# Expert weights carried with the rows, rows turned two tiles ahead, and nine norm roots by Newton's iteration on VectorE

## The chip, the cores and the metric

One Trainium2 chip, one core. The metric is the device time of one execution in microseconds (us), the median of the runs shown. Engines: PE (TensorE), DVE (VectorE), ACT (ScalarE), POOL (GpSimd), SP (SyncE, which issues plain DMAs).

## The reference, cut to what matters

```python
# x: [4, 1024, 128]; T = 4096 tokens, D = 128, E = 8 experts, FF = 512, top 2
v = causal_conv(x, ema_kernel(delta, alpha, beta, gamma)) + x * omega
x = layernorm(x + silu(v), eps=1e-5)                 # first norm
logits = x @ router_w.T + router_b
topk_vals, topk_idx = top_k(logits, 2)
topk_w = softmax(topk_vals)
out = 0
for e in range(8):
    cw = sum(where(topk_idx == e, topk_w, 0))
    out = out + (gelu(x @ w1[e].T + b1[e]) @ w2[e].T + b2[e]) * cw
h = layernorm(x + layernorm(out + x, eps=1e-12) * ln_w + ln_b, eps=1e-5)
```

The last line is short for two norms behind each other: one inside the expert block with `ln_w` and `ln_b`, then a residual and one without weights.

## The kernel before, in words

The 4096 tokens are 16 chunks of 256 (CH) or 32 tiles of 128. Three parts run one into the other.

*The routing chain, one chunk a after the other.* DVE scans the two moving averages (`scans`, L720). For the first seven chunks (HEAD = 7) PE sums them, later chunks do it on ACT and DVE (`scale_h1`, `mix_v`). ACT takes tanh, DVE forms s (`mix_s`), PE turns it to token-major and centres it (`turn_s`, L582, into bank_s), ACT squares (`squares`, L457, into ss), POOL takes the root as a power of -0.5 (L419, into rs_a), and DVE scales: logits (L748) and normed rows x2 (L750) in `norm`. Per batch of 2 or 4 tiles (11 batches, BATCHES), DVE picks the two best experts (`choose`), PE counts them (`count`), DVE adds the counts to running bases and so gets the row numbers in DRAM (`place`, L782), and at six batches it appends to the list of expert tiles (`append`). `append_rest` makes the rest of the list. Small steps there are linked: each waits for the one before (`link`).

*The expert tiles.* POOL scatters each tile of normed rows twice, once per chosen expert, into slots_in in DRAM (`scatter`, L400): 64 indirect DMAs. A row is 128 values and one integer that says where its answer goes. 71 slots (NSLOT) of 128 rows each are then worked off in order. SP loads the expert's w1 (L317) and the rows (L325), three slots ahead, w1 in a ring of five. PE turns the rows (`turn_x`, L616), ACT moves them to xT_sb (`move_x`, L478, two buffers), PE multiplies by w1 (`up`, L624), ACT takes gelu (L485), PE multiplies by w2 (`down`, L633, L635), ACT copies the answer (`move_y`, L493), POOL scatters it (`answer`, L409) into answers in DRAM. In PE's program a slot is up(n), turn_x(n + 1), down(n - 1), then perhaps a count or a turn_s. ACT's is move_x(n + 1), gelu(n), move_y(n - 1), then perhaps steps of the chain. Slots 0 to 40 are released in phases, as batches have been scattered; slots from 41 on need all 64 scatters. SP also clears the tail of each expert's rows (`clear_tail`, L306, eight DMAs), which needs the end of the routing.

*The closing part, 16 chunks.* SP gathers a chunk's answers (`load_y`, L334). The first gathers need answers 0 to 48. DVE's `close(j)` adds them, each times its weight, to x2 (L921, L926, four instructions), ACT squares (L501), POOL takes both norms' roots in one power (L429, into rs_d), DVE forms nmr, u and zl (L931, L939, L945) and the second norm's statistics, ACT writes the result (L471), and SP stores it. The weights come from one tanh over all tiles on ACT (at slot 36, `WTS_AT`) and two instructions on DVE (`weights`).

*What sets the order.* Every engine works in its program's order. Which step of the chain stands at which slot is written down in tables: S_AT (PE's turn_s), Q_AT (squares), H_AT, T_AT, X_AT (ACT), C_AT (PE's counts), T0_AT (tail clears), Y_AT, Z_AT, R_AT, O_AT (closing part). POOL's order is one list: all 64 scatters in order, with `A_AT` placing root a ahead of scatter A_AT[a], `EARLY` placing answers ahead of scatters, and `P_AT` placing closing roots behind answers.

## Time and profile before

| | us |
|---|---|
| median of 3 runs | 254.57 (253.44 to 255.09) |
| profiled execution, its own time | 254.04 |
| its span in the profile | 252.3 |
| mean granted PE clock | 0.917 of full speed |

| engine | busy us | share of the span | instructions |
|---|---|---|---|
| PE | 192.8 | 76% | 1549 |
| DVE | 143.3 | 57% | 652 |
| ACT | 158.8 | 63% | 642 |
| POOL | 169.4 | 67% | 192 |

Times in the rows are counted from the start of the span. A busy share is a mean over the three parts; which engine sets the pace has to be read part by part.

### The profile page before, as it was taken

The page shows a single profiled execution, that of the slowest core. Times are in us where ns is not written, and L with a number is a line of the kernel's source. Part 1 is how long each engine was busy: PE and PEld are TensorE (multiplying, and loading weights), DVE is VectorE, ACT ScalarE, POOL GpSimd, SP SyncE. Part 2 cuts the span into 40 slices and gives each one's busy share as a digit, 9 for nine tenths or more (in the row PEclk, how much of TensorE's full clock was granted, in tenths as well). Part 3 has the DMA queues.
Part 4 walks back from the last instruction along what each step waited for, and adds up shares of the span by engine and source line. Part 5 has one row for each costly group of instructions (what it writes and reads, how often), then busy time and mean ns, then how long its engine had stood idle before and what let it go on. Part 6 is the DMA issues. An engine that isn't in the chain of part 4 may idle for free.

```text
span 252.3 us, 6294 instructions
## 1 busy us (share of the span) xinstructions
PE 192.8 (76%) x1549; PEld 181.3 (72%) x1549; DVE 143.3 (57%) x652; ACT 158.8 (63%) x642; POOL 169.4 (67%) x192
## 2 busy tenths in 40 slices
PE   2997927979999759989389999999969988940000
PEld 1886917869999749989379989999959877830000
DVE  5689999559666766420593000000077898889820
ACT  3254352299987666577347666777759998964420
POOL 7137857857788878777877777777747767874220
PEclk9999985799999997999979999999999999995555
DMA  4905754446776474766168878777589899633110
GB/s 114 376 34 129 209 160 116 119 126 177 185 216 182 122 212 116 182 176 178 52 193 226 225 219 257 221 219 230 168 271 293 258 281 308 200 117 95 42 42 0
DMA packets 37373, 44.44 MB, mean 176 GB/s; under 512 B 5603, under 2 KB 25323, under 8 KB 37083
## 3 DMA queue, kind: packets, MB, share of 16 engines
q1 hardware_dynamic: 33019, 35.16, 50.9%
q0 software_dynamic: 4320, 8.89, 10.0%
q8 instruction: 14, 0.23, 0.4%
q14 instruction: 20, 0.16, 0.2%
HBM read 31.99 MB, written 12.04 MB: 175 GB/s over the span
## 4 chain that ended last, share of the span: by engine, by line
PE 25%; DMA 16%; DVE 16%; issue 14%; POOL 10%; ACT 8%; SPq 6%; POOLq 1%; ACTq 0%; DVEq 0%
PE bank_z L624 10%; PE bank_y L633 9%; DMA answers<-y_sb,xs 7%; POOL answers L409 6%; DMA xs<-slots_in 5%; DMA x_sb<-in_xT 4%; ACT gt L485 3%; POOL rs_d L429 2%; PE bank_z L602 2%; DVE h L720 2%; POOL slots_in L400 2%; PE bank_x L616 2%; SPq L259 1%; PE bank_s L582 1%; SPq L317 1%
## 5 line engine op out<-in xcount | busy, mean ns | idle before, releaser
L624 PE MATMUL bank_z<-xT_sb,w_now 128*128 128x128 f32 x568 | 80.6, 286 | 7.1 <-ACT xT_sb L478 6.9
L409 POOL DMA_INDIRECT answers<-y_sb,xs x71 | 70.2, 989 | 20.3 <-issue 13.8
L485 ACT ACTIVATE gt<-bank_z,w_now 128x128 f32<-128x128 f32 x284 | 81.3, 382 | 0.1
L633 PE MATMUL bank_y<-w,gt 128*128 x568 | 78.8, 283 | 2.1 <-ACT gt L485 2.1
L400 POOL DMA_INDIRECT slots_in<-xw,slots x64 | 64.1, 1002 | 21.0 <-issue 16.9
L624 PEld LDWEIGHTS bank_z<-xT_sb,w_now 128*128 128x128 f32 x568 | 70.3, 195 | 10.5 <-ACT xT_sb L478 9.6
L633 PEld LDWEIGHTS bank_y<-w,gt 128*128 128x128 f32 x568 | 70.6, 195 | 5.3 <-issue 3.5
L478 ACT ACTIVATE xT_sb<-bank_x 128x128 f32<-128x128 f32 x71 | 19.9, 280 | 37.1 <-PE bank_x L616 36.9
L921 DVE SCALAR_TENSOR_TENSOR z<-yg,wts,xw 128x128 f32<-128x128 f32 x32 | 10.0, 349 | 39.2 <-DMA yg<-answers 37.7
L429 POOL TENSOR_TENSOR rs_d<-ve_d,power 128x4 f32<-128x4 f32 x17 | 18.5, 1089 | 19.2 <-DVE ve_d L959 14.4
L493 ACT ACTIVATE y_sb<-bank_y 128x128 f32<-128x128 f32 x71 | 21.9, 308 | 1.8 <-PE bank_y L635 1.8
L616 PE MATMUL bank_x<-ident,xs 128*128 128x128 f32 x71 | 20.0, 281 | 3.6 <-DMA xs<-slots_in 3.6
L471 ACT ACTIVATE o_sb<-u,nmr,rs_d 128x128 f32<-128x128 f32 x32 | 14.4, 512 | 11.0 <-DVE nmr L931 11.0
L419 POOL TENSOR_TENSOR rs_a<-ss,power 128x2 f32<-128x2 f32 x16 | 11.6, 724 | 12.3 <-ACT sq L457 12.0
L582 PE MATMUL bank_s<-cr,s 128*128 128x136 f32 x64 | 12.4, 300 | 7.2 <-DVE s L736 5.4
L720 DVE TENSOR_TENSOR_SCAN h<-q,h,x_sb 128x256 f32<-128x256 f32 x24 | 16.7, 737 | 0.4 <-PE bank_y L570 0.3
L635 PE MATMUL bank_y<-b_rows,ones 128*128 x71 | 15.7, 221 | 0.0
L582 PEld LDWEIGHTS bank_s<-cr,s 128*128 128x128 f32 x64 | 9.5, 198 | 7.7 <-DVE s L736 5.8
L748 DVE SCALAR_TENSOR_TENSOR logit<-bank_s,rs_a,row_sb 128x8 f32<-128x8 f32 x32 | 5.7, 218 | 14.4 <-POOL rs_a L419 14.4
L457 ACT ACTIVATE sq<-bank_s 128x129 f32<-128x129 f32 x32 | 8.7, 286 | 8.0 <-PE bank_s L582 7.7
L616 PEld LDWEIGHTS bank_x<-ident,xs 128*128 128x128 f32 x71 | 10.3, 145 | 4.2 <-DMA xs<-slots_in 4.2
L501 ACT ACTIVATE sqz<-z 128x129 f32<-128x129 f32 x32 | 9.9, 322 | 1.8 <-DVE z L926 1.7
(139 smaller groups left out, 249.1 us busy)
## 6 DMA issues: line engine op xcount, KB each, us to landing
w_now<-in_w1b SPq DMA_DIRECT2D x71, 258.0 KB
xs<-slots_in SPq DMA_DIRECT2D x71, 64.5 KB
yg<-answers SPq DMA_DIRECT2D x16, 256.0 KB, 3.3
xb<-in_w2n SPq DMA_DIRECT2D x2, 1024.0 KB, 8.2
...
answers<-y_sb,xs POOLq DMA_INDIRECT x71
slots_in<-xw,slots POOLq DMA_INDIRECT x64, 3.4
```

Source lines behind the costliest of these rows:

```text
L400: pool.indirect_dma_start(out=xs_dram, out_offset=bass.IndirectOffsetOnAxis(ap=slots[:, top, t:t + 1], axis=0), in_=xw[top][:, t, :], in_o ...
L409: pool.indirect_dma_start(out=y_dram, out_offset=bass.IndirectOffsetOnAxis(ap=xs[n % XR][:].bitcast(i32)[:, D:D + 1], axis=0), in_=y_sb[n ...
L429: pool.tensor_tensor(rs_d[d % 2][:], ve_d[d % 2][:], power[:], ALU.pow).then_inc(drs_ready, 1)
L478: act.activation(xT_sb[n % 2][:], bank_x[:, n % 4 * P:(n % 4 + 1) * P], ACT.Copy).then_inc(xT_moved, 1)
L485: last = act.activation(gt[n % 2][:, cols], bank_z[n % 2][:, cols], ACT.Gelu, bias=w1_now[n % WR][:, FF + c:FF + c + 1])
L493: act.activation(y_sb[n % YR][:], bank_y[n % 2][:, 0:D], ACT.Copy).then_inc(y_moved, 1)
L582: last = pe.matmul(tiles_s[a % 2][:, i, 1:SW], s[a % 2][:, i * P:(i + 1) * P], cr[:], start=a >= HEAD, stop=True)
L616: pe.transpose(bank_x[:, n % 4 * P:(n % 4 + 1) * P], xs[n % XR][:, 0:D], ident[:]).then_inc(xsT_ready, 1)
L624: last = pe.matmul(bank_z[n % 2][:, cols], w1_now[n % WR][:, cols], xT_sb[n % 2][:], start=True, stop=True)
L633: pe.matmul(yb, gt[n % 2][:, c * P:(c + 1) * P], w2[:, bass.ds(e + c * P, P)], start=(c == 0), stop=False)
L635: pe.matmul(yb, ones[:], b2_rows[:, bass.ds(e, D)], start=False, stop=True).then_inc(y_ready, 1)
L720: dve.tensor_tensor_scan(h[a % 2][:, n, :], q[:, n:n + 1].to_broadcast([P, CH]), xc, first, ALU.mult, ALU.add).then_inc(ready, 1)
```

## The change

Three edits and new tables.

1. *Weights travel with the rows.* A row gets a second extra value (W = D + 2): its expert weight. DVE forms the difference of the two best logits in `choose`, ACT's new `gate(b)` (tanh, then two small copies into xw's last column) writes the weights per batch, and POOL's first scatter of a batch also waits for it. `move_y` multiplies the answer by the weight that came with its row, and `close` adds the two answers without weights (two instructions in place of four). `weights()` and the one tanh go.
2. *Rows turned two tiles ahead.* `turn_x(n + 2)` and `move_x(n + 2)` in slot n in place of n + 1, with three xT_sb buffers; gelu(n) stands ahead of move_x in ACT's slot.
3. *Nine roots on DVE.* `norm(a)` for a of 7 to 15 no longer waits for POOL's power but for ACT's squares, and takes the root itself: a first guess from the bits, three Newton steps of three instructions, all linked.

```diff
-W = D + 1
+W = D + 2
...
-S_AT = {7: 0, 8: 3, 9: 6, 10: 9, 11: 13, 12: 15, 13: 17, 14: 20, 15: 22}
-Q_AT = {7: 1, 8: 3, 9: 7, 10: 9, 11: 13, 12: 15, 13: 17, 14: 21, 15: 21}
-H_AT = {9: 1, 10: 1, 11: 4, 12: 8, 13: 11, 14: 13, 15: 15}
-T_AT = {8: 1, 9: 4, 10: 5, 11: 11, 12: 12, 13: 14, 14: 16, 15: 18}
-X_AT = {6: 6, 7: 6, 8: 9, 9: 13, 10: 13, 11: 17, 12: 17, 13: 26, 14: 28, 15: 28}
-C_AT = {5: 4, 6: 12, 7: 17, 8: 21, 9: 28, 10: 28}
-WTS_AT = 36
+S_AT = {7: 0, 8: 5, 9: 6, 10: 11, 11: 13, 12: 16, 13: 20, 14: 23, 15: 26}
+Q_AT = {7: 0, 8: 5, 9: 6, 10: 11, 11: 14, 12: 15, 13: 20, 14: 23, 15: 26}
+H_AT = {9: 0, 10: 2, 11: 6, 12: 9, 13: 13, 14: 15, 15: 20}
+T_AT = {8: 0, 9: 1, 10: 8, 11: 10, 12: 14, 13: 18, 14: 19, 15: 22}
+X_AT = {6: 4, 7: 7, 8: 12, 9: 15, 10: 15, 11: 18, 12: 24, 13: 26, 14: 28, 15: 31}
+G_AT = {5: 4, 6: 12, 7: 17, 8: 23, 9: 28, 10: 29}
+C_AT = {5: 4, 6: 12, 7: 18, 8: 24, 9: 27, 10: 29}
...
-T0_AT = [27, 32, 32, 33, 35, 35, 35, 36]
+T0_AT = [31, 32, 32, 32, 33, 36, 36, 36]
...
-A_AT = [0, 0, 1, 6, 8, 10, 18, 22, 24, 27, 31, 33, 36, 40, 47, 55]
-EARLY = {22: [0, 1], 24: [2, 3], 25: [4, 5], 30: [6], 31: [7, 8], 32: [9], 35: [10], 36: [11], 37: [12], 52: [13, 14], 56: [15], 57: [16], 61: [17], 63: [18, 19]}
+A_AT = [0, 0, 0, 5, 9, 11, 16]
+EARLY = {23: [0], 24: [1, 2, 3], 27: [4], 29: [5], 30: [6, 7, 8], 31: [9], 32: [10], 33: [11], 36: [12], 38: [13, 14, 15, 16], 40: [17, 18], 45: [19], 55: [20], 63: [21, 22, 23]}
...
             def scatter(b, k):
                 if k == 0:
                     pool.wait_ge(slots_ready, b + 1)
+                    pool.wait_ge(gate_ready, b + 1)
...
+            def gate(b):
+
+                act.wait_ge(rd_ready, b + 1)
+                tiles = slice(MB[b] - BATCHES[b], MB[b])
+                act.activation(rth[:, tiles], rd[:, tiles], ACT.Tanh, scale=0.5).then_inc(rth_ready, 1)
+                act.wait_ge(rth_ready, b + 1)
+                for top, half in ((0, 0.5), (1, -0.5)):
+                    last = act.activation(xw[top][:, tiles, D + 1], rth[:, tiles], ACT.Copy, scale=half, bias=0.5)
+                last.then_inc(gate_ready, 1)
...
-                at_least(act, z_ready, n - 1)
-                act.activation(xT_sb[n % 2][:], bank_x[:, n % 4 * P:(n % 4 + 1) * P], ACT.Copy).then_inc(xT_moved, 1)
+                at_least(act, z_ready, n - 2)
+                act.activation(xT_sb[n % 3][:], bank_x[:, n % 4 * P:(n % 4 + 1) * P], ACT.Copy).then_inc(xT_moved, 1)
...
-                act.activation(y_sb[n % YR][:], bank_y[n % 2][:, 0:D], ACT.Copy).then_inc(y_moved, 1)
+                act.activation(y_sb[n % YR][:], bank_y[n % 2][:, 0:D], ACT.Copy, scale=xs[n % XR][:, D + 1:W]).then_inc(y_moved, 1)
...
             move_x(0)
+            move_x(1)
             for n in range(NSLOT):
-                if n + 1 < NSLOT:
-                    move_x(n + 1)
                 gelu(n)
+                if n + 2 < NSLOT:
+                    move_x(n + 2)
...
                 up(n)
                 e_of[n] = expert(n)
-                if n + 1 < NSLOT:
-                    turn_x(n + 1)
+                if n + 2 < NSLOT:
+                    turn_x(n + 2)
...
+            def root(y, x):
+
+                link(dve.tensor_scalar(y.bitcast(i32), x.bitcast(i32), -0.5, ROOT, ALU.mult, ALU.add))
+                for step in range(3):
+                    link(dve.tensor_tensor(half[:], y, y, ALU.mult))
+                    link(dve.scalar_tensor_tensor(half[:], x, -0.5, half[:], ALU.mult, ALU.mult))
+                    last = dve.scalar_tensor_tensor(y, half[:], 1.5, y, ALU.add, ALU.mult)
+                    if step < 2:
+                        link(last)
+                last.then_inc(root_ready, 1)
...
             def norm(a):
-                dve.wait_ge(rs_ready, a + 1)
+                if a < HEAD:
+                    dve.wait_ge(rs_ready, a + 1)
+                else:
+                    dve.wait_ge(ss_ready, a + 1)
+                    root(rs_a[:, a % 2, :], ss[:, a % 2, :])
...
-                    for k in range(2):
-                        last = dve.scalar_tensor_tensor(z[:, k, 0:D], src[2 * k], w[k][0], x2[:, 2 * j + k, 0:D],
-                                                        ALU.mult, ALU.add)
-                    last.then_inc(za_ready, 1)
+                    dve.tensor_tensor(z[:, :, 0:D], yg[j % GR][:, :, 0, :], x2[:, 2 * j:2 * j + 2, 0:D], ALU.add)\
+                        .then_inc(za_ready, 1)
                     dve.wait_ge(za_ready, j + 1)
-                    for k in range(2):
-                        last = dve.scalar_tensor_tensor(z[:, k, 0:D], src[2 * k + 1], w[k][1], z[:, k, 0:D],
-                                                        ALU.mult, ALU.add)
-                    last.then_inc(z_done, 1)
+                    dve.tensor_tensor(z[:, :, 0:D], yg[j % GR][:, :, 1, :], z[:, :, 0:D], ALU.add).then_inc(z_done, 1)
```

Y_AT, Z_AT, R_AT, O_AT and P_AT of the closing part move by up to three slots either way; the first gathers stay at slot 53.

## Rows read from the trace of the kernel before

**Rows 1.** Chain of waits: start us, us, what; four places of the span
```profile
core 0 of [0], span 252.3 us
...
144.15 3.71 DMA xs<-slots_in
...
177.81 2.82 DMA answers<-y_sb,xs
...
182.54 4.69 DMA xs<-slots_in
```

**Rows 2.** Timeline of POOL: start us, us, instruction [idle before <-what ended it]
```profile
54.70 0.72 POOL L419 TENSOR_TENSOR rs_a<-ss,power 128x2 f32<-128x2 f32 x1 [2.51 <-ACT sq L457]
...
98.21 0.96 POOL L400 DMA_INDIRECT slots_in<-xw,slots  x1 [0.30 <-issue]
...
101.46 0.96 POOL L400 DMA_INDIRECT slots_in<-xw,slots  x1 [0.30 <-issue]
...
139.87 0.96 POOL L400 DMA_INDIRECT slots_in<-xw,slots  x1 [0.31 <-issue]
...
176.55 0.96 POOL L409 DMA_INDIRECT answers<-y_sb,xs  x1 [0.30 <-issue]
```

**Rows 3.** Groups of POOL, 17.4 to 177: busy us, mean ns | idle before, releasers
```profile
L400 POOL DMA_INDIRECT slots_in<-xw,slots x64 | 64.1, 1002 | 21.0 <-issue 16.9 <-DVE slots L782 3.2 <-ACT xw L464 0.9
L409 POOL DMA_INDIRECT answers<-y_sb,xs x49 | 48.2, 984 | 14.5 <-issue 9.0 <-ACT y_sb L493 2.7 <-DMA answers<-y_sb,xs 2.7
L419 POOL TENSOR_TENSOR rs_a<-ss,power 128x2 f32<-128x2 f32 x14 | 10.2, 726 | 4.7 <-ACT sq L457 4.4
```

**Rows 4.** Timeline of PE: a count, ups of slots 42 and 43, turn of slot 46
```profile
124.86 0.19 PE L594 MATMUL bank_r<-both,before 128*128 128x24 bf16 x1 [4.19 <-DVE both L766]
...
155.93 1.11 PE L624 MATMUL bank_z<-xT_sb,w_now 128*128 128x128 f32 x8
...
157.94 1.11 PE L624 MATMUL bank_z<-xT_sb,w_now 128*128 128x128 f32 x8
...
162.89 0.27 PE L616 MATMUL bank_x<-ident,xs 128*128 128x128 f32 x1
```

**Rows 5.** Waits of DVE, 55 to 130: us in total, times, longest us
```profile
DVE spos L775 <- PE bank_r L596: 15.4, 5, 9.3
DVE logit L748 <- POOL rs_a L419: 11.1, 5, 3.7
```

**Rows 6.** Timeline of DVE in the closing loop
```profile
226.63 0.16 DVE L931 SCALAR_TENSOR_TENSOR nmr<-mv_d,rs_d 128x2 f32<-128x2 f32 x1 [0.29 <-POOL rs_d L429]
...
228.78 0.62 DVE L921 SCALAR_TENSOR_TENSOR z<-yg,wts,xw 128x128 f32<-128x128 f32 x2
...
230.07 0.16 DVE L931 SCALAR_TENSOR_TENSOR nmr<-mv_d,rs_d 128x2 f32<-128x2 f32 x1
...
230.96 0.42 DVE L945 TENSOR_TENSOR zl<-z,row_sb 128x256 f32<-128x256 f32 x1
```

**Rows 7.** Timeline of POOL in the closing loop, the same round
```profile
228.93 1.10 POOL L429 TENSOR_TENSOR rs_d<-ve_d,power 128x4 f32<-128x4 f32 x1 [1.09 <-DVE ve_d L959]
```

**Rows 8.** Timeline of DVE: links of a list, the last batch's row numbers
```profile
79.68 0.17 DVE L788 TENSOR_SCALAR F<-F 128x8 f32<-128x8 f32 x1
...
80.96 0.26 DVE L805 SCALAR_TENSOR_TENSOR fits<-acc,place_n,dv 128x40 f32<-128x40 f32 x1
...
125.70 0.19 DVE L782 TENSOR_REDUCE slots<-prod 128x4 int32<-128x32 f32 x1
```

**Rows 9.** Groups of ACT, 200 to 220: busy us, mean ns | idle before
```profile
L501 ACT ACTIVATION_READ_ACCUMULATOR sqz<-z 128x1 f32 x12 | 2.5, 211 | 0.0
```

**Rows 10.** Windows: us, busy of PE, PEld, DVE, ACT, POOL, clock, DMA share
```profile
17.40:139.00 121.60, 100.66 (x815) 95.85 (x815) 80.80 (x377) 75.42 (x304) 93.13 (x97) 0.93 0.59 160
```

**Rows 11.** Timeline of SP: the load of slot 46's rows
```profile
157.21 0.33 SPq L325 DMA_DIRECT2D xs<-slots_in  x1
```

**Rows 12.** The page, DMA issues: count, median us from issue to landing
```profile
slots_in<-xw,slots POOLq DMA_INDIRECT x64, 3.4
```

58 lines of the change are left out of this document (34 added, 24 removed).

## The prediction

> **What bounds the kernel now.** I read the chain of waits first, then POOL's groups and timeline, then PE, SP and VectorE in the middle, and last the closing loop. Below, slot n is one expert tile: turn(n) on PE, its move to SBUF on ScalarE, up(n), gelu(n), down(n), the answer's copy, and answer n, which POOL scatters.
>
> In the chain the first thing to see is the start of the closing part: answers land at 177.81 + 2.82 = 180.63, and the expert rows whose load stands behind the gathers on SP take 4.69 us to land [rows 1]. The first gather needs answers 0 to 48, and POOL issues answer 48 at 176.55 [rows 2]. So the closing part starts by POOL's queue. That queue is full: from 17.4 to 177 it holds 64 scatters, 49 answers and 14 roots, 64.1 + 48.2 + 10.2 = 122.5 us busy, and most of the 40.2 us between them is the 0.30 us that the issue of an indirect DMA costs [rows 3]. A DMA takes 0.96 + 0.30 = 1.27 us of the queue and a root 0.72: from 98.21 to 101.46 there are two DMAs and one root, 3.25 = 2 x 1.27 + 0.72 [rows 2, 3]. The largest wait is 2.51 us at 54.70, for ScalarE's squares [rows 2].
>
> PE alone would be quicker: a slot takes 2.01 us when nothing holds it (155.93 to 157.94), yet PE stood 4.19 us at 124.86 for VectorE's routing [rows 4]. That routing had itself waited for a root in POOL's queue: between 55 and 130 VectorE stood 11.1 us in five waits for roots, and 15.4 us for PE's counts [rows 5].
>
> The closing loop hangs on a root too. POOL starts one at 228.93, 1.10 us long, and VectorE's nmr follows at 230.07; the round before it nmr waited 0.29 us for POOL. A round is 226.63 to 230.07 = 3.44 us [rows 6, 7].
>
> **Part 1: nine roots leave POOL.** That is 9 x 0.72 = 6.5 us less queue ahead of answer 48. The wait of 2.51 us at 54.70 goes with the first of them; in its place answers 1 to 3 now stand ahead of scatter 24, where POOL (1.27 us each) catches up with PE (2.01 us a slot) and loses about 3 x 0.74 = 2.2 us, less the little it lags: 1.9. So answer 48 goes at 176.55 - 6.5 - 2.5 + 1.9 = 169.4. The last scatter gains less, for 24 answers stand ahead of it where 20 did: 139.87 - 6.5 + 4 x 1.27 - 0.6 = 137.9 [rows 2].
>
> VectorE gets ten instructions of 128x2 for each root, each waiting for the one before. The trace has no such group. Nearest are the linked 128x8 ones that make a list: six links from 79.68 to 80.96, 0.21 us each; the dearest there is 0.26 busy and 0.03 behind it, 0.29 [rows 8]. From below the bound is 0. I take 0.21, the row nearest in form and size: 2.1 us a norm, 19 us for nine. Against them stand the 11.1 us of waits for roots, which go; the other 7.9 fit into the 15.4 us of waits for PE [rows 5], since counts and turns are placed at other slots. So I take the routing to end no later than now, and POOL hides the rest: its scatters waited 3.2 us in all for VectorE's row numbers [rows 3]. Without that cover it is rival 3.
>
> By the Trainium skill ("VectorE: DVE Perf Modes", section on the TRN2 errata) every instruction pays a fixed term, measured there as about 150 cycles at 0.96 GHz, and small tiles are to be avoided; this speaks against ten two-element instructions. By it a norm costs an estimated 10 x 0.156 = 1.6 us, nine 14 us. The linked rows here say 0.21 each, and they decide.
>
> **Part 2: weights travel with the rows.** A gate is three small ScalarE instructions per batch, for eleven batches. The nearest row is ScalarE's accumulator read, 0.21 us [rows 9], so some 0.6 to 0.9 us a gate with the link, and from below 0. ScalarE is 75 us busy of 122 in this stretch [rows 10], and a gate stands where it would mostly wait for PE: 0 on the path. If a gate comes before its logits, it holds the next gelu; that is part of rival 1. POOL's first scatter of a batch waits for the gate as well, but the gates stand some slots ahead of it. Two more floats of weight make rows of 520 instead of 516 bytes: under 1%, 0 us. The scale on the answer's copy: 0, the instruction is there already. The late tanh and two weight instructions ran while VectorE waited for the gather, so their going is worth 0. In the closing loop, z becomes two adds of 128x256, 0.42 each, for two pairs of 0.62 [rows 6]: 0.4 us less a round, 6 us over 16. Each round is held by the root, though, with 0.0 to 0.3 us of room on VectorE; I count 0.5 us in all, between 0 and 6.
>
> **Part 3: rows turned two tiles ahead.** It hides ScalarE's move of a turned tile when ScalarE is busy. In exchange PE needs the rows one slot sooner, and PE takes its work in order. Slot 46's rows are asked for at 157.21 and turned at 162.89, 5.68 us later; two ahead leaves 3.67 [rows 4, 11]. Rows land after 3.71 us in one measured wait and 4.69 beside the gathers [rows 1]. In the plain stretch this is just even. Behind each hold of SP (eight tail clears, slot 41, the first gather) PE loses up to one slot more, 2.0 us, since the waiting turn now stands ahead of one more up and down. Slot 41's rows need every scatter: 137.9 plus 3.4 us, the median landing [rows 12], to 5 us gives the load at about 143, turned at 146.7; then two ups and two downs less one, 3.0 us: up(41) at 149.7. Now it is 155.93 - 2.0 = 153.9. Slot 52 follows at 149.7 + 11 x 2.01 = 171.8. SP asks for the rows of slot 56 by 1.28 us after that (157.21 - 155.93), at 173.1, and is free for the first gather.
>
> **Sum.** Answers: 169.4 plus 4.1 (176.55 to 180.63) = 173.5. SP: 173.1 and its issue, 173.5. Of two equal waits one is likely late, so I take 174.3 for 180.6: -6.3. The closing part runs as now, -0.5. Together -6.8 on the profiled execution, 254.04 us (span 252.3 [rows 1] and 1.7 around it). The median of the runs shown, 254.57, is 0.5 above it; less 6.8 it is **247.8**.
>
> **Rivals.**
> 1. *PE does not get ahead.* Longer norms hold the counts, gates hold gelu, and each hold of SP costs one slot more. PE then reaches slot 52 only with the last scatter's gain, 2 us, and the gather follows it: 252. For it speaks the room of the rows, down from 5.68 to 3.67. Against it: from 17.4 to 139 PE is busy 100.66 of 121.60 us [rows 10], so there are 20 us of gaps to win from. 20%.
> 2. *The closing loop is VectorE's own.* Then the 0.4 us come off every round, 14 x 0.38 = 5.3 us more than summed: 243. For it: the last rounds have only 0.02 us of room. Against it: POOL releases nmr in the round at 226.63 with 0.29 us to spare [rows 6]. 12%.
> 3. *Slower: the link.* Newton's steps set the end of the scatters. The last batch's row numbers come at 125.9 [rows 8]; its four scatters take 5.1 us, so this decides once they come after 139.87 - 5.1 = 134.8, which is 8.9 us later. If no wait for PE shrinks, nine norms add 90c - 11.1 us, and c must be over 0.222 us a link. At 0.29, the dearest row, the numbers come at 140.9 and the last scatter at 146, 6 us late and every slot behind it too: 261. Against it: c is 0.21, and some of the 15.4 us should go. 8%.
> 4. *The turn ahead does nothing*: PE's wait for xT_sb becomes a wait for rows. That costs 1 to 2 us of the forecast, 249.5, and lies inside its 60%.
>
> **How the numbers follow.** Forecast 247.8, 60%; rival 1, 252, 20%; rival 2, 243, 12%; rival 3, 261, 8%. A measurement of this kernel can tell about 1% from no change: faster is under 252.0, slower over 257.1. Faster: nearly all of the forecast, half of rival 1, and rival 2, 0.80. Same: most of the other half and what the forecast loses, 0.12. Slower: rival 3, 0.08. The range leaves out rival 3, most of rival 2 and the outer end of rival 1: 244.0 to 252.5.
>
> **What would show it.** Step 1: no root in POOL's queue past the seventh, answer 48 near 169.5, last scatter near 138. VectorE: ten links a norm, 0.21 apart, last row numbers before 134.8. Step 3: PE waits for xs, not for xT_sb, and slot 42 starts near 151.7. The end: first gather near 174, rounds of 3.4 to 3.6 us. The prediction is wrong if links are 0.25 or more, if slot 42 starts after 155, or if rounds fall to 3.1.

## The result, and the profile after

The changed kernel takes 252.23 us (median of 10 runs, 249.21 to 254.32), the kernel before 254.32 us in the same comparison (10 runs, 252.28 to 255.73): a ratio of 0.9895, 95% interval 0.9857 to 0.9932. A second comparison gave 0.9891 (0.9850 to 0.9932). So the change brings 1.1%, 2.7 us, where I forecast 6.8. The time lies just inside the range that I gave (244.0 to 252.5), with well under half of the gain.

The first profiled execution of the changed kernel (253.78 us, span 252.0) fell on a disturbed run, as did that of the version with only the turn two ahead (262.12 us), so the rows below are of a second one of the changed kernel (250.28 us, span 248.4); the line numbers are the same. Against the profiled execution of before (254.04 us) this one gained 3.8 us, a little more than the medians say.

GpSimd's groups from 17.4 to 169 us, and places of its timeline, answer to [rows 2, 3]:

```profile
L406 POOL DMA_INDIRECT slots_in<-xw,slots x64 | 64.6, 1009 | 19.2 <-issue 17.5 <-ACT xw L477 0.9 <-DVE slots L830 0.4
L415 POOL DMA_INDIRECT answers<-y_sb,xs x49 | 47.5, 970 | 14.9 <-issue 10.1 <-ACT y_sb L512 2.7 <-DMA answers<-y_sb,xs 2.1
L425 POOL TENSOR_TENSOR rs_a<-ss,power 128x2 f32<-128x2 f32 x5 | 3.8, 770 | 3.8 <-ACT sq L466 3.7
```

```profile
136.80 0.96 POOL L406 DMA_INDIRECT slots_in<-xw,slots  x1 [0.30 <-issue]
...
168.37 0.96 POOL L415 DMA_INDIRECT answers<-y_sb,xs  x1 [0.30 <-issue]
...
177.44 0.96 POOL L415 DMA_INDIRECT answers<-y_sb,xs  x1 [1.33 <-ACT y_sb L512]
178.42 1.04 POOL L435 TENSOR_TENSOR rs_d<-ve_d,power 128x4 f32<-128x4 f32 x1
...
182.11 1.15 POOL L435 TENSOR_TENSOR rs_d<-ve_d,power 128x4 f32<-128x4 f32 x1
...
186.36 1.31 POOL L435 TENSOR_TENSOR rs_d<-ve_d,power 128x4 f32<-128x4 f32 x1 [1.42 <-ACT sqz L520]
```

Nine roots have left the queue, and it is as full as before. The last scatter came at 139.87 and now comes at 136.80, answer 48 at 168.37 for 176.55 [rows 2]. The three roots at the bottom are the first of the closing part (root 0, 1 and 2). Root 0 starts right behind answer 53, and that answer waited 1.33 us for its copy: GpSimd is no longer what is late here, PE's slots are.

VectorE now takes a root in ten chained instructions; these are the first three, the last and what follows (the timeline, in chunk 7). Then the end of its routing, and its waits from 55 to 130 us, which answer to [rows 5, 8]:

```profile
52.56 0.16 DVE L772 TENSOR_SCALAR rs_a<-ss 128x2 int32<-128x2 int32 x1
52.76 0.16 DVE L774 TENSOR_TENSOR half<-rs_a 128x2 f32<-128x2 f32 x1
52.95 0.23 DVE L775 SCALAR_TENSOR_TENSOR half<-ss,half 128x2 f32<-128x2 f32 x1
...
54.39 0.16 DVE L776 SCALAR_TENSOR_TENSOR rs_a<-half,rs_a 128x2 f32<-128x2 f32 x1
54.59 0.36 DVE L794 SCALAR_TENSOR_TENSOR logit<-bank_s,rs_a,row_sb 128x8 f32<-128x8 f32 x2
...
120.08 0.19 DVE L830 TENSOR_REDUCE slots<-prod 128x4 int32<-128x32 f32 x1
```

```profile
DVE spos L823 <- PE bank_r L622: 5.0, 3, 3.7
```

From 52.56 to 54.59 there are ten links, 0.203 us each. The waits for roots (11.1 us) are gone, those for PE's counts fell from 15.4 to 5.0, and the last batch's row numbers come at 120.08 instead of 125.70. From 17.4 to 139 us VectorE is busy 95.56 us where it was 80.80, and PE 106.76 where it was 100.66 [rows 10]:

```profile
17.40:139.00 121.60, 106.76 (x898) 101.06 (x897) 95.56 (x478) 89.28 (x360) 92.94 (x94) 0.96 0.64 180
```

PE: slots 42 and 43 ([rows 4] shows them at 155.93 and 157.94), the rows of slots 57 and 58 being turned, and PE's waits up to 176 us. Then SP, which requests them:

```profile
150.11 1.11 PE L650 MATMUL bank_z<-xT_sb,w_now 128*128 128x128 f32 x8
...
152.11 1.11 PE L650 MATMUL bank_z<-xT_sb,w_now 128*128 128x128 f32 x8
...
178.90 0.33 PE L642 MATMUL bank_x<-ident,xs 128*128 128x128 f32 x1 [1.62 <-DMA xs<-slots_in]
...
181.62 0.33 PE L642 MATMUL bank_x<-ident,xs 128*128 128x128 f32 x1 [0.32 <-DMA xs<-slots_in]
```

```profile
PE bank_x L642 <- DMA xs<-slots_in: 6.0, 6, 2.4
PE bank_x L642 <- ACT xT_sb L497: 1.1, 1, 1.1
```

```profile
171.16 0.33 SPq L330 DMA_DIRECT2D xs<-slots_in  x1
172.16 1.68 SPq L339 DMA_DIRECT2D yg<-answers  x3
174.39 0.36 SPq L322 DMA_DIRECT2D w_now<-in_w1b  x1
174.93 0.36 SPq L330 DMA_DIRECT2D xs<-slots_in  x1
```

PE's products no longer wait for moved rows; its turns wait for the rows themselves, 6.0 us in six places. SP works in order as well, so a request that has to wait holds back all that stand behind it; I call that a hold of SP. At 172.16 SP issues the first three gathers in one go, 8.4 us earlier than before (180.54), and the rows of slot 57 stand behind them, 3.77 us after those of slot 56. PE meets them in slot 55. The chain goes through the loads of slots 58 and 63, which take 4.76 and 4.36 us, as one did in [rows 1]:

```profile
176.81 4.76 DMA xs<-slots_in
...
188.45 0.41 SPq L344
...
190.98 4.36 DMA xs<-slots_in
```

The second hold is the dearer one. SP has waited for a result of ScalarE until 188.45, stores it (L344), issues two more gathers, and requests the rows of slot 63 only at 190.98:

```profile
188.91 0.99 SPq L339 DMA_DIRECT2D yg<-answers  x2
```

```profile
195.38 0.48 PE L642 MATMUL bank_x<-ident,xs 128*128 128x128 f32 x1 [2.61 <-DMA xs<-slots_in]
```

PE stands 2.61 us for them, with the product behind answer 60, and closing root 5 stands behind answer 60 in GpSimd's list.

Last, a pass of the closing loop on VectorE and GpSimd, for [rows 6, 7]:

```profile
231.56 0.43 DVE L959 TENSOR_TENSOR z<-yg,xw 128x256 f32<-128x256 f32 x1
232.02 0.43 DVE L962 TENSOR_TENSOR z<-yg,z 128x256 f32<-128x256 f32 x1
232.88 0.16 DVE L965 SCALAR_TENSOR_TENSOR nmr<-mv_d,rs_d 128x2 f32<-128x2 f32 x1 [0.44 <-POOL rs_d L435]
233.06 0.61 DVE L973 SCALAR_TENSOR_TENSOR u<-zl,rs_d,xb 128x128 f32<-128x128 f32 x2
233.78 0.42 DVE L979 TENSOR_TENSOR zl<-z,row_sb 128x256 f32<-128x256 f32 x1
```

```profile
231.69 1.15 POOL L435 TENSOR_TENSOR rs_d<-ve_d,power 128x4 f32<-128x4 f32 x1 [2.32 <-DVE ve_d L993]
235.17 1.01 POOL L435 TENSOR_TENSOR rs_d<-ve_d,power 128x4 f32<-128x4 f32 x1 [2.32 <-DVE ve_d L993]
```

The additions are shorter, and VectorE now stands 0.44 us for the root. A pass takes 235.17 - 231.69 = 3.48 us, as before.

So the start of the closing part is 7.3 us earlier (root 0 at 178.42, before at 185.72), its end 4.0 us (root 16 at 238.09, before at 242.08). The gain of the middle came as forecast and a little more; 3.2 us of it were lost between root 0 and root 6 (203.40, before 207.53), 2.1 of them in the one pass from root 4 to root 5 (5.53 us, before 3.47), the one with the second hold. From there on both kernels take 34.6 to 34.7 us for ten passes.

### The profile page after: what moved, and what is told of

Read it like the earlier page. It is cut to its first block, busy times and chain, and to the rows that moved or that the text cites. A ratio compares the mean times of both kernels' runs of the same rounds, so it can differ in the third digit from the quotient of the medians.

```text
span 252.0 us, 6395 instructions
## 1 busy us (share of the span) xinstructions
PE 193.5 (77%) x1549; PEld 182.8 (73%) x1549; DVE 152.6 (61%) x718; ACT 169.3 (67%) x674; POOL 164.0 (65%) x183
## 4 chain that ended last, share of the span: by engine, by line
POOL 22%; issue 17%; PE 16%; DMA 14%; DVE 13%; ACT 7%; SPq 6%; POOLq 1%; ACTq 0%; DVEq 0%
POOL slots_in L406 10%; POOL answers L415 9%; DMA xs<-slots_in 6%; PE bank_y L659 6%; PE bank_z L650 5%; DMA x_sb<-in_xT 4%; POOL rs_d L435 3%; ACT gt L504 3%; DMA answers<-y_sb,xs 2%; PE bank_z L628 2%; DVE h L747 2%; SPq L339 2%; DMA slots_in<-xw,slots 2%; DVE u L973 1%; PE bank_x L642 1%
## 5 line engine op out<-in xcount | busy, mean ns | idle before, releaser
L504 ACT ACTIVATE gt<-bank_z,w_now 128x128 f32<-128x128 f32 x284 | 81.4, 378 | 17.4 <-PE bank_z L650 15.3
L650 PE MATMUL bank_z<-xT_sb,w_now 128*128 128x128 f32 x568 | 79.6, 284 | 0.0
L659 PEld LDWEIGHTS bank_y<-w,gt 128*128 128x128 f32 x568 | 71.4, 197 | 3.7 <-issue 2.5
L959 DVE TENSOR_TENSOR z<-yg,xw 128x256 f32<-128x256 f32 x16 | 6.8, 427 | 50.6 <-DMA yg<-answers 44.6
L512 ACT ACTIVATE y_sb<-bank_y,xs 128x128 f32<-128x128 f32 x71 | 28.1, 396 | 8.5 <-PE bank_y L661 7.6
L435 POOL TENSOR_TENSOR rs_d<-ve_d,power 128x4 f32<-128x4 f32 x17 | 19.6, 1154 | 17.4 <-DVE ve_d L993 13.5
L497 ACT ACTIVATE xT_sb<-bank_x 128x128 f32<-128x128 f32 x71 | 21.3, 300 | 12.2 <-PE bank_x L642 12.1
L642 PEld LDWEIGHTS bank_x<-ident,xs 128*128 128x128 f32 x71 | 10.2, 144 | 19.3 <-DMA xs<-slots_in 15.4
L425 POOL TENSOR_TENSOR rs_a<-ss,power 128x2 f32<-128x2 f32 x7 | 5.6, 806 | 11.5 <-ACT sq L466 11.4
L973 DVE SCALAR_TENSOR_TENSOR u<-zl,rs_d,xb 128x128 f32<-128x128 f32 x32 | 9.9, 350 | 1.8 <-POOL rs_d L435 0.9
```

Of the source, the lines that this page charges most:

```text
L435: pool.tensor_tensor(rs_d[d % 2][:], ve_d[d % 2][:], power[:], ALU.pow).then_inc(drs_ready, 1)
L497: act.activation(xT_sb[n % 3][:], bank_x[:, n % 4 * P:(n % 4 + 1) * P], ACT.Copy).then_inc(xT_moved, 1)
L504: last = act.activation(gt[n % 2][:, cols], bank_z[n % 2][:, cols], ACT.Gelu, bias=w1_now[n % WR][:, FF + c:FF + c + 1])
L512: act.activation(y_sb[n % YR][:], bank_y[n % 2][:, 0:D], ACT.Copy, scale=xs[n % XR][:, D + 1:W]).then_inc(y_moved, 1)
L642: pe.transpose(bank_x[:, n % 4 * P:(n % 4 + 1) * P], xs[n % XR][:, 0:D], ident[:]).then_inc(xsT_ready, 1)
L650: last = pe.matmul(bank_z[n % 2][:, cols], w1_now[n % WR][:, cols], xT_sb[n % 3][:], start=True, stop=True)
```

## The experiments

Theory A, to begin with, was that the turn two ahead makes PE stop one slot earlier behind SP's first gathers, that answer 54 waits behind this stop, and that the closing roots wait behind the answer in GpSimd's list. Its rivals: the new lists of the closing work lose the time (B), ScalarE's extra work does (C), the closing loop through the root does not let the shorter additions count (D). Each time is given as ratio to the kernel before, with its 95% interval. "Root 0 to 16" are the starts of the closing roots in GpSimd's timeline.

| version | ratio | root 0 | root 6 | root 16 |
|---|---|---|---|---|
| before | 1 | 185.72 | 207.53 | 242.08 |
| changed | 0.9891 (0.9850 to 0.9932) | 178.42 | 203.40 | 238.09 |
| gathers later | 0.9867 (0.9814 to 0.9920) | 179.13 | 203.19 | 237.85 |
| rows turned one ahead | 0.9780 (0.9736 to 0.9824) | 175.75 | 200.72 | 235.38 |
| old closing lists | 0.9838 (0.9784 to 0.9892) | 180.35 | 201.97 | 236.69 |
| second zl buffer | 0.9876 (0.9825 to 0.9927) | 179.33 | 203.72 | 237.11 |
| one ahead, old closing lists | 0.9707 (0.9647 to 0.9766) | 177.38 | 199.92 | 234.62 |
| the same, second zl buffer | 0.9601 (0.9539 to 0.9664) | 176.87 | 198.09 | 230.55 |
| changed, rows asked earlier | 0.9729 (0.9695 to 0.9762) | 176.53 | 198.75 | 233.41 |

**Gathers later.** The first gathers stand one slot later in SP's list:

```
-Y_AT = [53, 53, 53, 54, 57, ...
+Y_AT = [54, 54, 54, 55, 57, ...
```

> The changed kernel, with only SP's list altered: the first three gathers of answers stand one slot later in it (54 instead of 53) and the fourth at 55, so that the rows of slot 57 are requested ahead of the gathers and not behind them. In the changed kernel those rows were requested at 176.12 us and PE, which now turns them in slot 55, stood from 177.60 to 181.26 for them with the answer product 54 behind them; answer 54 is ahead of the closing root 1 in GpSimd's list. Theory A (the turn two ahead turns SP's hold into a stop that travels through GpSimd's order into the closing loop): the stop of 3.7 us goes, root 1 comes at 182 to 183 us instead of 185.44, and the time falls by 2 to 4 us, to a ratio of 0.975 to 0.983 against the kernel before. Rival C (the closing part is paced by ScalarE's load, scaled copies and gates): the stop goes, later slots take the time up again, within 0.5 us of the changed kernel's 0.9895. Rival B' (the first gathers half a microsecond later cost the loop what the rows gain): ratio 0.99 to 0.995.

Measured 0.9867: no clear difference from the changed kernel, and theory A's range missed. Product n is here PE's multiplication by w1 in slot n. The rows of slot 57 were there in time (product 56 at 178.35 instead of 180.19), but those of slot 58 now stood behind the gathers. Product 57 came at 181.90 (182.91 in the changed kernel) and product 62, behind the second hold, at 197.38 (197.59). The first stop was moved, not removed, and the second stayed. Root 1 came at 182.32; the 185.44 of the first execution had not been typical, as the second one shows (182.11).

**Rows turned one ahead.** Part 3 undone, all else kept:

```
-                if n + 2 < NSLOT:
-                    turn_x(n + 2)
+                if n + 1 < NSLOT:
+                    turn_x(n + 1)
...
             for n in range(NSLOT):
+                if n + 1 < NSLOT:
+                    move_x(n + 1)
                 gelu(n)
-                if n + 2 < NSLOT:
-                    move_x(n + 2)
```

> The changed kernel with its third part undone: rows are turned one slot ahead, copied ahead of the slot's GELU, with two row buffers, as in the kernel before; Newton's roots, the weights that travel with the rows and all placements stay. Theory A: the middle loses what the turn two ahead brought there (the first product of slot 42 back from 150.4 towards 153 to 156 us, the first gather from 173.6 to 176 to 180), but the stop behind SP's hold comes a slot later (PE gets products 56 and 54 out first), so the closing part gives most of it back: the time is within 1.5 us of the changed kernel, ratio 0.984 to 0.996. If the turn two ahead is what carries the whole gain and costs nothing later, the ratio is 1.00 to 1.02 (the 6 us of the middle come on top of 252.2, less the 4 us that are lost again today).

Measured 0.9780, faster than the changed kernel by 1.1% and outside both ranges: I had thought the middle would lose. PE's waits up to 176 us:

```profile
PE bank_x L641 <- DMA xs<-slots_in: 3.0, 2, 2.4
PE bank_z L649 <- ACT xT_sb L497: 2.4, 2, 1.5
```

Half of the waits for rows are gone, though waits for the moved rows are back, and they are no longer than 2.4 us in all. PE reaches slot 42 at 146.06 instead of 150.11 and slot 52 at 166.11 instead of 170.16; scatters and answer 48 stay where they were (136.89 and 168.45). Root 0 stands behind answer 53 in GpSimd's list, and this follows PE: 174.77 instead of 177.44, and root 0 at 175.75 instead of 178.42. The first gather goes 1.1 us earlier as well, at 171.1. The closing part then takes 59.6 us from root 0 to 16, as in the changed kernel (59.7): the turn two ahead costs in the middle, not there.

**Old closing lists.** The five lists that place the closing work, as before:

```
-Y_AT = [53, 53, 53, 54, 57, 59, 59, 62, ...
+Y_AT = [53, 53, 55, 55, 56, 59, 61, 62, ...
```

(and Z_AT, R_AT, O_AT and P_AT likewise)

> The changed kernel with the five lists that place the closing work (gathers, squares, results, output DMAs and closing roots by slot) as the kernel before has them; all else as changed. Rival B (the new lists themselves lose the time, by putting three gathers in one hold at slot 53 instead of two): the third gather at slot 55 frees SP, and the time falls by 2 to 3 us, ratio 0.978 to 0.983. Theory A: two gathers in front of slot 57's rows hold SP until the same answer 48, so the stop shortens by one gather's issue alone, 0.5 us of 3.7; squares and roots one slot later cost about as much: within 1 us of the changed kernel, ratio 0.985 to 0.995.

Measured 0.9838, between the two ranges. The closing part takes 56.3 us, as long as before (56.4), but it starts later, at 180.35, so that its end comes only 1.4 us earlier. The pass from root 4 to 5 is back at 3.37 us. So the new lists start the closing part earlier and lengthen it by more. Three gathers instead of two stand in the first hold, and in the second the first store and two gathers stand at slot 59, where the old lists have one gather. Which of the five lists counts for how much was not separated, and the intervals of this version and the changed kernel overlap.

**Second zl buffer.** VectorE makes the weighted product while GpSimd takes the root:

```
                 if has_z:
...
+                    dve.tensor_tensor(zl[j % 2][:], z[:, :, 0:D],
...
                 if has_o:
                     dve.wait_ge(drs_ready, j)
...
                 if has_u:
...
-                if has_z:
-                    dve.tensor_tensor(zl[:], z[:, :, 0:D],
```

> The changed kernel with a second buffer for the product of the closing norm's input and its weight, so that VectorE makes that product right behind the two additions and ahead of its wait for GpSimd's root, instead of behind the root. In the changed kernel VectorE stands 0.43 to 0.56 us for the root in each pass at the end (228 to 236 us), while a pass takes 3.40 to 3.47 us as in the kernel before, where it did not stand at all. Theory D (the additions' saving of half a microsecond a pass falls into the wait for the root, and the loop root, shift, scaled sum, statistics is what sets a pass): a pass gets shorter by the 0.45 us that the product takes, to 3.0 us, wherever the loop is what is late, that is from about pass 6 on: 2 to 4.5 us in all, ratio 0.972 to 0.982. If the loop is paced by the answers' arrival instead (gathers, PE's slots), the passes keep their 3.4 us, and the time stays within 0.5 us of the changed kernel's.

Measured 0.9876, no clear difference. The last passes fell to 3.0 and 3.1 us (roots at 224.95, 227.96, 231.07, 234.19), as the theory said. Up to pass 11 the slots pace the loop: from 179 to 221 us VectorE waits 5.6 us for ScalarE's squares and GpSimd 6.1 us for ScalarE's copies of answers, and nothing came of it there.

**One ahead with old closing lists.** The two edits above together.

> The run with rows turned one slot ahead (0.978 of the kernel before) and, with it, the five lists of the closing work as the kernel before has them (which alone gave 0.984 against the changed kernel's 0.9895). So of the change only Newton's roots, the weights that travel with the rows and the lists of the middle are left. In the run with rows one ahead, root 1 came at 179.60 us and root 2 only at 185.47, behind answer 55, which stood behind the rows of slot 57 and three gathers in one hold of SP. Theory A: with the third gather at slot 55 the passes 0 to 4 take 3.2 to 3.9 us each as in the run with the old lists, root 4 comes at 190.5 to 192 us instead of 193.5, and the time is another 1 to 2 us lower: ratio 0.970 to 0.976. If the two are one and the same gain (both only shorten the stop at slots 56 to 58), the ratio stays 0.977 to 0.981.

Measured 0.9707: another 0.7%, in the range for two separate gains, though the intervals of the two versions overlap. Root 0 to root 16 takes 57.2 instead of 59.6 us, but root 0 comes later here too, and root 16 only 0.8 us earlier. The single root 4 (193.04) hardly moved, so the gain came a little later than I wrote, by root 6.

**Only the turn two ahead**, on the kernel before (the edits of "rows turned one ahead" the other way round).

> The kernel before with the turn two slots ahead alone (three row buffers, the copies of the rows behind the slot's GELU); roots, weights, lists and placements as before. My prediction's theory (PE waits for the copy of the rows, 6.9 us in all, and this goes): the time falls by 1 to 3 us, ratio 0.988 to 0.996. Theory A, sharpened by the run with rows one ahead (PE meets every hold of SP one slot earlier: three waits for rows of 5.7 us in the middle against one or two of 3.0, and again in the closing part, for a pace of 2.00 us a slot that is the same either way): nothing is won and 1 to 4 us are lost, ratio 1.004 to 1.016. The theories part at 1.000.

Measured 1.0217 (1.0152 to 1.0283): slower, by more than theory A had it, and the theory of my prediction is out. PE's waits from 50 to 180 us:

```profile
PE bank_x L617 <- DMA xs<-slots_in: 8.2, 6, 3.8
```

Before, these were 1.4 us in two, beside 3.8 us for the moved rows. The longest here, 3.83 us, ends at 130.00. It stands behind SP's first clearing of a tail, which the lists of before place at slot 27 and for which SP waits 10.6 us, for the end of the routing. The kernel before waits 1.24 us there. The changed kernel has that clearing at slot 31, and its waits there are 0.5 us and less.

**Roots on GpSimd.** The version with rows one ahead, with the nine roots back in GpSimd's list:

```
-A_AT = [0, 0, 0, 5, 9, 11, 16]
+A_AT = [0, 0, 0, 5, 9, 11, 18, 22, 24, 27, 31, 33, 36, 40, 47, 55]
```

> The run with rows one slot ahead, with the nine roots of chunks 7 to 15 back on GpSimd, at the places that the kernel before gives them among the scatters; the rest of that run stays (weights with the rows, new lists). If the roots are what carries the gain (theory N: each costs GpSimd its 1.09 us and holds back scatters and early answers behind VectorE's squares), the last scatter comes at 139 to 141 us instead of 136.9, answer 48 at 174 to 177 instead of 168.4, and the time is 3 to 6 us above that run's: ratio 0.990 to 1.002. If the weights with the rows carry it (theory W: the closing part's VectorE passes and no table of weights at the end), the ratio stays at 0.978 to 0.985.

Measured 1.0231 (1.0172 to 1.0290): theory N, and far more than its range; the last scatter came at 150.33 and answer 48 at 181.89. The lists around the roots had been made for a kernel without them, so this alone does not price the roots. Nor does one of these nine cost GpSimd the 1.09 us that I wrote: that is a closing root of 128x4, these take 0.72 us [rows 3].

**Second zl buffer on top of one ahead and old lists.**

> Rows one slot ahead, the old lists of the closing work, and the second buffer for the weighted product, so that VectorE makes it while GpSimd takes the root. The second buffer alone gave 0.9876 on the changed kernel, where passes 12 to 16 came 3.01 to 3.12 us apart instead of 3.3 to 3.5, but the passes before them were paced by the answers. Theory D+A: with the stops in passes 0 to 6 shorter, more passes come from VectorE's and GpSimd's own loop, and the shorter loop brings 1.5 to 3 us on top of the run without it: ratio 0.958 to 0.968 if that run is at 0.970 to 0.976. Rival: up to pass 11 the answers pace the loop in this version too, and only the last five passes gain, 0.35 us each: 1.5 to 2 us or less, ratio at most 0.8% below that of the run without it.

Measured 0.9601, 1.1% below the version without it: theory D+A. A pass on VectorE and the roots on GpSimd:

```profile
224.44 0.43 DVE L957 TENSOR_TENSOR z<-yg,xw 128x256 f32<-128x256 f32 x1
...
225.36 0.42 DVE L963 TENSOR_TENSOR zl<-z,row_sb 128x256 f32<-128x256 f32 x1
225.76 0.16 DVE L968 SCALAR_TENSOR_TENSOR nmr<-mv_d,rs_d 128x2 f32<-128x2 f32 x1
```

```profile
224.53 1.20 POOL L435 TENSOR_TENSOR rs_d<-ve_d,power 128x4 f32<-128x4 f32 x1 [1.91 <-DVE ve_d L990]
227.64 1.01 POOL L435 TENSOR_TENSOR rs_d<-ve_d,power 128x4 f32<-128x4 f32 x1 [1.91 <-DVE ve_d L990]
```

The product fills what was VectorE's wait, and a pass takes 3.11 us instead of 3.48.

**Only Newton's roots**, on the kernel before: the function root and its use from chunk 7 on, A_AT cut to seven entries, every other list as it was.

> The kernel before with the nine roots of chunks 7 to 15 taken by VectorE in ten chained steps, and nothing else: slots, weights, turn and all lists stay as they were, so the scatters and the early answers keep their places in GpSimd's list, less the nine roots. Theory N (the roots on GpSimd, 1.09 us each and a handover both ways, are what VectorE's chunks and GpSimd's scatters wait for; the run with the roots back on GpSimd lost 4.5% of the kernel before's time): VectorE's waits for a root (11.1 us in 5) go, the last scatter comes at 134 to 139 us and answer 48 at 168 to 172, and the time falls by 4 to 7 us: ratio 0.972 to 0.985. Rival L (the gain needs the new lists of the middle, since GpSimd's early answers still stand where they were ahead of scatters): within 2 us of the kernel before, ratio 0.992 to 1.005.

Measured 1.0145 (1.0104 to 1.0186), slower than either theory had it. Both theories looked at GpSimd, and the time goes elsewhere. PE ahead of slot 15, and ScalarE's waits from 55 to 130 us:

```profile
85.81 1.68 PE L630 MATMUL bank_z<-xT_sb,w_now 128*128 128x128 f32 x8 [3.27 <-ACT xT_sb L484]
```

```profile
ACT sq L463 <- PE bank_s L588: 4.7, 4, 1.9
ACT xw L470 <- DVE xw L775: 4.6, 3, 2.7
ACT t L442 <- DVE h L726: 3.8, 2, 2.4
```

```profile
82.30 0.42 ACT L470 ACTIVATE xw<-xw 128x256 f32<-128x256 f32 x1 [0.84 <-DVE xw L775]
85.09 0.51 ACT L442 ACTIVATE t<-h,cf 128x256 f32<-128x256 f32 x1 [2.37 <-DVE h L726]
```

In the kernel before these three waits of ScalarE were 3.5, 2.1 and 3.5 us, and ahead of slot 15 it stood 1.34 us for the scan (h) and not at all for the chunk (xw). ScalarE comes to the second copy of a chunk (xw) and to the scaling of a scan (t) at the slots that its lists say, but VectorE's chunk has become about 2 us longer, ten links of 0.2. ScalarE stands at both, the next rows are not moved, and PE stands behind that. VectorE's waits for PE's counts, which I had counted on as cover, hardly shrank: 13.7 us for 15.4. The last batch's row numbers come at 130.01, 4.3 us later than before, slot 42 at 160.48, 4.6 us later, and root 0 at 189.93, 4.2 us later.

**Only the weights with the rows**, on the kernel before (gates placed at the counts' slots).

> The kernel before with only the weights made per batch, scattered with the rows and applied in the copy of the answer; the gate of each batch stands where the batch is counted. Roots on GpSimd, turn one ahead, lists as before. My prediction priced it at nothing on the path but the two additions in the first pass (0.5 us). Theory W0: the additions are 0.46 us shorter a pass, and in the closing loop VectorE then stands for GpSimd's root for as long; the table of weights at the end is gone but lay inside a wait: ratio 0.995 to 1.003. Theory W1 (the gates on ScalarE hold back the scatters, and the scaled copy, 0.40 against 0.31 us, holds back ScalarE in each slot): 1.005 to 1.020.

Measured 1.0062 (1.0035 to 1.0089): a small loss, at the lower end of W1's range. Every closing root lies within 0.6 us of its place in the kernel before, so where the 0.6% lies was not found. 0.4 us of it shows in the pass from root 14 to 15, 3.83 us where it was 3.40.

**The changed kernel again.** Unaltered; its rows are those shown above.

> The changed kernel once more, unaltered, for a second execution of its trace, since the other runs' traces show the stop ahead of slot 24 shorter (4.3 us) than its first one did (6.4 us). Theory A says the pattern stays with smaller numbers: PE stops for rows three times in the middle and once at slot 56, root 0 of the closing part comes at 177 to 179 us, root 6 at 203 to 206, and the ratio is again 0.985 to 0.994. If the stop at slot 56 (7.0 us) was that one execution's, root 1 follows root 0 by less than 4.5 us.

Measured 0.9891. The stops are there, smaller than in the first execution: slot 24 begins 5.4 us after slot 23 (6.4 there), slot 56 4.0 us after slot 55 (7.0 there). Root 1 follows root 0 by 3.7 us, so the 6.7 us of the first execution were its own, and with them most of what I had first built theory A on.

**Unscaled copy.** The fastest version so far with the copy of the answer made without its scale, the weights thus left out of the result.

> The version with rows one ahead, the old lists of the closing work and two buffers for the weighted product (0.960), with the copy of the answer made without its scale: the weights are still computed and travel with the rows but are left out of the result, so that ScalarE's copy takes 0.31 us instead of 0.40. Rival C (ScalarE paces the slots from 56 on, where it is 90% busy): some 15 copies by 0.09 us, 1 to 1.5 us less, ratio 0.954 to 0.957. Theory A (slots are paced by PE's 2.00 us and by the rows, the passes by the loop): the time stays within 0.5 us, ratio 0.958 to 0.963.

Measured 0.9612 (0.9572 to 0.9652) against 0.9601: no gain. Rival C is out as far as the scaled copy goes; the gates were not taken out by themselves.

**Rows asked for earlier.** The changed kernel, turn two ahead kept:

```
-XR, WR, YR, GR, OR = 37, 5, 33, 4, 4
+XR, WR, YR, GR, OR = 37, 6, 33, 4, 4
-AHEAD = 3
+AHEAD = 4
```

> The changed kernel (rows turned two ahead) with each tile's weights and rows requested four slots ahead instead of three, and six weight buffers instead of five, so that SP's place relative to the slots stays and every request stands one slot earlier in its list. In the changed kernel PE waits 5.7 us in 3 for rows up to slot 53 and another 4 us at slot 56. If the turn two ahead costs because PE comes to the rows one slot earlier while they are requested as before (theory A), the earlier request gives that back: PE's waits for rows in the middle fall to 1 to 3 us, root 0 comes at 175 to 177 us instead of 178.4, and the time falls by 2 to 3.5 us, ratio 0.975 to 0.981, as with rows turned one ahead (0.978). If the cost is the order of the copies on ScalarE (the copy of the rows behind the GELU) or the turn's place on PE, nothing changes: 0.986 to 0.992.

Measured 0.9729 (0.9695 to 0.9762), 1.6% below the changed kernel and a little better than expected; root 0 at 176.53 is in the range. PE's waits for rows up to 176 us, and from 176 to 230:

```profile
PE bank_x L642 <- DMA xs<-slots_in: 4.8, 3, 3.3
...
PE bank_x L642 <- DMA xs<-slots_in: 2.6, 3, 1.7
```

In the changed kernel they are 6.0 us in six and, in the closing part, 5.7 in four. The middle kept more of them than I expected (the rows of slot 41 need the last scatter, whenever they are asked for), the closing part lost more than half, and product 56 came at 176.16 instead of 180.19. The closing part takes 56.9 us from root 0 to root 16 with the new closing lists kept, and the pass from root 4 to 5 takes 3.85 us, so what had made it long under these lists was rows that landed late behind SP's holds. Nothing of the turn's place or of ScalarE's order was altered here, so it is the distance from the request to the turn that cost the time. The edit asks for the weights earlier too and gives them a sixth buffer, but no wait of PE in either trace is one for weights.

**Old chunk lists, new roots.** The version with rows one ahead, with S_AT, Q_AT, H_AT, T_AT, X_AT, G_AT and C_AT as before (G_AT, which has no list before, at its places from the run with only the weights):

```
-X_AT = {6: 4, 7: 7, 8: 12, 9: 15, 10: 15, 11: 18, 12: 24, ...
+X_AT = {6: 6, 7: 6, 8: 9, 9: 13, 10: 13, 11: 17, 12: 17, ...
```

> The run with rows one ahead (0.978), with the lists that place the work of chunks 7 to 15 on PE and ScalarE (turn of the chunk, squares, scaling, tanh, second copy, count, gate) as the kernel before has them; Newton's roots, GpSimd's list and the closing lists stay new. Newton's roots alone gave 1.0145 with VectorE's last batch of slots at 130.0 us, against 125.7 in the kernel before and 118.1 with everything new. Theory L1 (the chunk lists carry it: they let PE and ScalarE reach the turn and the squares of a chunk when VectorE's longer chunk needs them, and count batch 9 at slot 27 instead of 28): the last batch is back at 125 to 130 us, the last scatter at 139 to 142, ratio 0.993 to 1.012. Theory L2 (GpSimd's list carries it): stays within 0.6% of 0.978.

Measured 1.0156 (1.0126 to 1.0186), theory L1 and beyond its range: last batch at 131.03, last scatter at 143.65. PE stands 3.34 us ahead of slot 15 for the moved rows, as in the run with Newton's roots alone:

```profile
86.14 1.16 PE L649 MATMUL bank_z<-xT_sb,w_now 128*128 128x128 f32 x8 [3.34 <-ACT xT_sb L497]
```

Four runs that all carry the weights make a square of roots and lists: roots on GpSimd with old lists 1.006, with new lists 1.023; on VectorE with old lists 1.016, with new lists 0.978. Two of its sides change one thing only: with the roots on VectorE the new chunk lists bring 3.8%, and among new lists the roots on VectorE bring 4.5%. The corner of 1.006 has the old closing and GpSimd lists too, where the others have the new ones, so the sides that meet there change more than one thing. That Newton's roots lose with old lists stands on the clean run above (1.0145 against the kernel before); that the new chunk lists lose with the roots on GpSimd was not shown.

**Old GpSimd list.** The version with rows one ahead, with EARLY, T0_AT and the first seven entries of A_AT as before.

> The run with rows one ahead (0.978), with GpSimd's list of early answers, the places of the first seven roots and of SP's clearing of tails as the kernel before has them; Newton's roots and the lists of the chunks stay new. Theory L2 (early answers 4 and 5 ahead of scatter 25, 7 and 8 ahead of 31 and so on hold back the scatters where PE's slots come late): the scatters come later by what each such answer waits, the last at 139 to 142 us, ratio 0.985 to 1.000. Theory L1 (the chunk lists carry the gain): VectorE's last batch of slots stays at 118 to 120 us, the last scatter within 1.5 us of 136.9, ratio 0.975 to 0.984.

Measured 0.9853 (0.9807 to 0.9898), at the edge between the two: the chunk lists carry most (3.8%), GpSimd's 0.7%, with intervals that overlap slightly. Not as I thought, though: the last scatter came at 135.47, earlier than with the new list, and answer 48 at 172.07, 3.6 us later, since fewer answers had gone ahead of the scatters.

**Second zl buffer on the kernel before.**

> The kernel before with a second buffer for the weighted product, made ahead of the wait for GpSimd's root. There the four scaled additions take VectorE 1.23 us of each pass and it does not stand for the root at all (its shift starts 0.02 to 0.04 us behind the root's end). If a pass is VectorE's own work, moving 0.45 us of it ahead of the root only delays the shift and the sum by 0.45 us and shortens nothing: ratio 0.997 to 1.003. If the loop through GpSimd's root sets the pass, as in the changed kernel, it shortens the pass by up to 0.45 us: ratio 0.975 to 0.990. The passes themselves say the same: 3.41 us (VectorE's own) or 3.0.

Measured 0.9948 (0.9924 to 0.9972), between the ranges, but the passes decide. VectorE's shift in two of them:

```profile
228.89 0.15 DVE L936 SCALAR_TENSOR_TENSOR nmr<-mv_d,rs_d 128x2 f32<-128x2 f32 x1
...
232.31 0.15 DVE L936 SCALAR_TENSOR_TENSOR nmr<-mv_d,rs_d 128x2 f32<-128x2 f32 x1
```

3.42 us, VectorE's own work from end to end. The half per cent comes from single passes before these: the ones behind roots 7, 9 and 11 took 3.0 to 3.2 us. So in these last passes the shorter additions and the second buffer are worth 0.35 us a pass only together.

**The fastest versions.** Rows asked for earlier, old closing lists, second zl buffer, with the turn one ahead and two ahead:

> Rows turned one slot ahead, old closing lists, two buffers for the weighted product (0.960), with weights and rows requested four slots ahead and six weight buffers. With the turn one ahead, PE's waits for rows in the middle are few (3.0 us in 2), but at slots 41 and 57 it still stands (4.9 and 4.0 us in the run's trace). If the earlier request works on these too: root 0 stays at 176 to 177 us, root 4 comes a microsecond earlier, ratio 0.954 to 0.960. If turning one ahead had already taken the same gain, nothing is left: 0.959 to 0.964.

> The same with the turn two ahead kept, as the change has it. On the changed kernel's closing lists the earlier request made the turn two ahead 0.5% faster than the turn one ahead with the late request (0.973 against 0.978). If the turn's place no longer matters once the rows are there, this is within 0.4% of the version with one ahead and the early request. If the turn two ahead is worth something by itself when the rows are there (the copy of the rows lies behind the GELU and off PE's path), it is 0.4 to 1% faster than that version; if PE still comes a slot too early to SP's holds at slots 40 and 56, 0.4 to 1% slower.

Measured 0.9565 (0.9519 to 0.9611), 242.43 us against 253.17, and 0.9597 (0.9554 to 0.9641), 243.44 us. The first is the fastest run here, 3.3% below the changed kernel. The two do not part beyond their intervals, nor does the first from the 0.9601 without the early request: once the turn is one ahead, asking earlier brings little or nothing.

## Why the prediction was wrong

**What bounds the kernel**: right for the kernel before. In the changed kernel answer 48 still carried the first gather with it (168.37 and 172.16), but root 0 then waited for answer 53 and so for PE. With rows one ahead answer 48 came at the same time and root 0 2.7 us earlier.

**Part 1**: right in the numbers. Answer 48 was forecast at 169.4 and came at 168.37, the last scatter at 137.9 and 136.80, a link was 0.21 and is 0.203 us, the routing "no later than now", and it came 5.6 us earlier. By the Trainium skill ("VectorE: DVE Perf Modes", section on the TRN2 errata) ten instructions were an estimated 1.6 us a norm; the trace has 2.03, and decides. But the cover that I named for the nine longer norms ("counts and turns are placed at other slots") was not a remark; it decides the sign. With the lists of before, Newton's roots alone lose 1.5%: ScalarE stands for VectorE at the second copy and at the scan, and the waits for PE hardly shrink. I had looked for the cost on VectorE, not on the engine that waits for it in a fixed order.

**Part 2**: the two additions were counted at 0.5 us and were worth nothing in the changed kernel: VectorE now waits 0.44 us for the root in each pass. The scaled copy was counted at 0; it takes longer, but the unscaled one gains nothing. A row grows by one value of four bytes, not by "two more floats", which changes nothing. The weights with the rows cost 0.6% by themselves, where I had 0 for them.

**Part 3**: wrong in sign. I gave PE's waits for the moved rows as what would go and priced the earlier need for rows at up to 2.0 us behind each hold of SP. Slot 42 came at 150.11 for my 151.7, which looks like a hit and is luck, since with rows one ahead it comes at 146.06. The gain of the middle was Part 1's and its lists'; the turn two ahead took 2.7 us of it before root 0 (178.42 against 175.75). My rival 4 named this mechanism, a wait for moved rows that becomes a wait for rows, and gave it 1 to 2 us; it measures 1.1%, 2.8 us, and 2.2% on the kernel before. The distance of 3.67 us that I called "just even" was too short beside the gathers, where the chain shows rows that took 4.76 and 4.36 us to land.

**The sum**: two steps failed, Part 3's gain and "the closing part runs as now, -0.5". The closing part took 59.7 us from root 0 to root 16 where it had taken 56.4. With the old closing lists it takes 56.3, and 56.9 with the new ones when rows are asked for one slot earlier. I had read only that the gathers came earlier, and not that three of them now stood in one hold of SP with the rows of slot 57 behind, and a store and two more in the next with the rows of slot 63 behind. Nor had I read that root 0 stands behind answer 53, so that PE's lag counts there, whatever the gather does. In time the lists are the 0.5 to 0.7% between the pairs with new and old closing lists (0.989 and 0.984, 0.978 and 0.971); each pair's intervals overlap, but both point the same way, and root 16 comes 1.4 and 0.8 us earlier. Without these lists and Part 3 the version stands at 0.971, 246.9 us, about what I had forecast for the change with both. That this number comes near is luck, since Part 3 was in my sum as a gain.

**The rivals**: the time is that of rival 1 (252), but not for its reason, since PE did get ahead, by 5.8 us at slot 42. Rival 2 is out: passes stayed at 3.48 us. Rival 3 is out: the links took 0.203 us; only with the lists of before do the longer norms end the routing later, by 4.3 us. None of my signs of being wrong showed (links of 0.25, slot 42 after 155, rounds of 3.1): I had set none for the waits behind SP's holds or for the length of the closing part.

**Open**: where the 0.6% of the weights alone lie, and which closing list costs what. That the turn two ahead costs twice as much on the kernel before as within the change fits the 3.83 us behind the clearing at slot 27, but no run moves that clearing alone.
